# Two interleaved sequences: a shorter distance, the modulation rows in the first one's stream, and a plan with paces and pauses

**Profiler page.** One profiled execution on the slowest core, in us unless ns is written; L12 is line 12 of the kernel. 1 busy time (PEld: TensorE's weight loads), 2 busy tenths in 40 slices (PEclk: granted clock), 3 DMA queues, 4 the chain that ended last, 5 costly groups with the idle time before them and its releaser, 6 DMA issues. The chain is left out here.

```text
span 754.4 us, 15891 instructions; the slowest of 8 cores (748.6 to 754.4 us)
## 1 busy us (share of the span) xinstructions
PE 594.6 (79%) x6260; PEld 399.1 (53%) x6260; DVE 472.5 (63%) x1077; ACT 388.6 (52%) x1116; POOL 167.2 (22%) x231
## 2 busy tenths in 40 slices
PE   2878899967867879899998997966878767786746
PEld 2545666645543455566565674554554445454533
DVE  2374777764976767567566567865783775585632
ACT  1335777843322344673663863635737726764622
POOL 0112121011016205105225000421431242241000
PEclk9989999988988989999999998996999997999997
DMA  8900000000000000000000000020020020020000
GB/s 217 311 4 2 1 3 2 2 1 1 2 0 1 0 1 1 2 3 1 2 2 0 2 2 1 1 50 1 2 50 1 1 50 1 2 50 1 16 1 14
DMA packets 6071, 15.19 MB, mean 20 GB/s; under 512 B 941, under 2 KB 3373, under 8 KB 5486
## 3 DMA queue, kind: packets, MB, share of 16 engines
q1 hardware_dynamic: 5998, 14.18, 6.7%
HBM read 9.99 MB, written 0.52 MB: 14 GB/s over the span
## 5 line engine op out<-in xcount | busy, mean ns | idle before, releaser
L845 ACT ACTIVATE s_probs<-ps,s_nm 128x384 f32<-128x384 f32 (+3 forms) x256 | 134.1, 532 | 67.1 <-DVE s_nm L1135 65.6
L1135 DVE TENSOR_REDUCE s_nm<-ps 128x1 f32<-128x384 f32 (+3 forms) x256 | 112.7, 481 | 46.9 <-PE ps L493 46.8
L489 PE MATMUL ps<-s_k,s_q 64*128 64x384 f32 (+3 forms) x512 | 101.7, 487 | 2.8 <-ACT s_q L905 1.5
L575 PE MATMUL ps<-s_turn,s_v 128*32 128x128 f32 (+1 forms) x1280 | 92.0, 282 | 13.6 <-DVE s_turn L1152 13.0
L1152 DVE COPY s_turn<-ps 128x512 f32<-128x512 f32 (+1 forms) x112 | 68.5, 611 | 52.1 <-PE ps L530 50.3
L530 PE MATMUL ps<-ident,s_probs 64*128 64x64 f32 x1536 | 73.3, 232 | 31.6 <-ACT s_probs L845 31.3
L530 PEld LDWEIGHTS ps<-ident,s_probs 64*128 64x128 f32 x1536 | 58.9, 141 | 63.5 <-issue 60.3
L865 ACT COPY s_turn<-ps 128x512 f32<-128x512 f32 (+1 forms) x112 | 58.9, 525 | 55.8 <-PE ps L530 55.3
L575 PEld LDWEIGHTS ps<-s_turn,s_v 128*32 128x32 f32 (+1 forms) x1280 | 67.4, 125 | 25.0 <-ACT s_turn L865 10.8
L1004 POOL COPY s_blank<-s_sums 128x512 f32<-128x512 f32 x32 | 19.6, 612 | 215.1 <-DVE s_sums L1100 215.1
L1015 POOL TENSOR_TENSOR s_o<-s_turn 128x256 f32<-128x256 f32 x64 | 48.8, 784 | 73.5 <-DVE s_turn L1192 73.4
(11 more groups left out here) (167 smaller groups left out, 1019.6 us busy)
## 6 DMA issues: line engine op xcount, KB each, us to landing
s_o<-s_v SPq DMA_DIRECT2D x4, 512.0 KB, 4.4
w1qkv<-in_w1qkv_dram SPq DMA_DIRECT2D x1, 1536.0 KB, 10.5
wqkv<-in_wqkv_dram SPq DMA_DIRECT2D x1, 1536.0 KB, 14.0
s_o<-s_v SPq DMA_DIRECT2D x4, 384.0 KB, 6.0
s_o<-in_wmod_dram SPq DMA_DIRECT2D x2, 384.0 KB, 5.5
gw<-in_gw_dram SPq DMA_DIRECT2D x1, 682.0 KB, 16.7
s_k<-in_masks_dram SPq DMA_DIRECT2D x1, 544.0 KB, 10.0
s_x<-in_x_dram SPq DMA_DIRECT2D x2, 256.0 KB, 10.2
```

The lines of the kernel that those rows point to most:

```text
L489: pe.matmul(st.bank(e)[:, at:at + n], st.q[half, to_q, qt * P:(qt + 1) * P], st.k[half, tile, 0:n], start=True, stop=False)
L575: ins = pe.matmul(st.bank(2)[rows:rows + A.out, qt * P:(qt + 1) * P], v, part, start=(kt == 0), stop=(kt == qt))
L845: ins = act.activation(st.probs[:, 2 * (k % 2) + e, at:at + width], st.bank(e)[:, at:at + width], ACT.Exp, bias=st.nm[:, col:col + 1], sca ...
L1135: ins = dve.tensor_reduce(st.nm[:, col:col + 1], st.bank(e)[:, at:at + n], AX.X, ALU.max, negate=True)
```

**Starting point.**

| what | value |
|---|---|
| device time, three runs | 757.92, 766.24, 767.7 us (median 766.24) |
| the profiled execution | 756.24 us, its span 754.4 us (slowest core) |
| spans of the cores | 748.6 to 754.4 us |
| mean granted TensorE clock, two dies | 0.934, 0.939 |
| TensorE busy | 594.6 us (79%) |
| VectorE (DVE) busy | 472.5 us (63%) |
| ScalarE (ACT) busy | 388.6 us (52%) |
| GpSimd (POOL) busy | 167.2 us (22%) |

**Computes.**

```python
mod = (_silu(L0_c) @ L0_wmod).reshape(L0_c.shape[0], 6, 1, -1)
sa, ca, ga, sb, cb, gb = (mod[:, 0], mod[:, 1], mod[:, 2], mod[:, 3], mod[:, 4], mod[:, 5])
ga = (2 * (ga >= 0) - 1) * jnp.maximum(jnp.abs(ga), 0.25)
...
h = _layernorm(x, axis=-1) * (1 + ca) + sa
x = x + ga * _L0_attn_ref(h, ...)      # 8 heads, two softmaxes of width 16 each, their difference
h = _layernorm(x, axis=-1) * (1 + cb) + sb
x = x + gb * _L0_ffn_ref(h, ...)       # picks 1 of 64 units in each of 8 blocks
...
x = x + ga * _L1_attn_ref(h, ...)      # 16 heads of 64, rotary, causal
h = _layernorm(x, axis=-1) * (1 + cb) + sb
x = x + gb * _L1_ffn_ref(h, ...)       # 2 layers: shifted tokens, window 64 attention, gated MLP
```

**Modification.** The distance becomes 16.8 us. The paces inside a pair step of the attention are shifted by some tenths. Each sequence gets a table that gives each stage a pace (a factor on its planned length) and a pause ahead of it, and every planned time is sent through that table. The rows of the modulation are written in the stream of the first sequence, inside its first attention, and the second sequence waits for five of the steps on `s_gate` instead of for all of them.

```diff
-BEHIND = 36.0
+BEHIND = 16.80
...
     def evict(self, k):
-        return self.turn(k) + 0.8
+        return self.turn(k) + 1.01
...
     def keep(self, c):
-        return self.mix(c) + 0.7
+        return self.mix(c) + 0.82
...
-WIDE = Pace(4.8, (0.75, 1.4), (1.55, 2.35), 3.3, 3.3, 7.2)
-NARROW = Pace(6.2, (1.5, 2.2), (2.3, 4.2), 7.55, 6.2, 10.4)
+WIDE = Pace(4.8, (0.30, 1.40), (1.55, 2.35), 3.43, 3.30, 7.38)
+NARROW = Pace(6.2, (1.50, 2.20), (2.30, 4.20), 7.29, 6.20, 10.71)
...
+PACES = [
+    {
+        "mod": (1.034, 0.0), "norm0": (1.0, 0.0), "qkv0": (0.713, 0.0), "att0": (1.0, 0.0), "end0": (1.028, 0.0), "norm1": (1.0, 0.0),
+        "ffn0": (1.238, 0.0), "norm2": (1.0, 0.0), "proj1": (1.0, 2.39), "att1": (1.0, 0.0), "proj2": (1.0, 0.0), "att2": (1.0, 0.32),
+        "rest": (1.0, 0.0), "norm3": (1.0, 0.0), "shift0": (0.896, 0.0), "proj3": (0.938, 0.0), "att3": (1.0, -0.0), "tail0": (1.0, 0.0),
+        "norm4": (1.098, 0.0), "gate0": (1.0, -0.0), "shift1": (1.018, 0.0), "proj4": (1.0, 0.0), "att4": (1.0, 0.0), "tail1": (1.134, 1.46),
+        "norm5": (1.0, 0.45), "gate1": (1.0, 0.0),
+    },
+    {
+        "mod": (1.031, 0.0), "norm0": (1.0, 0.0), "qkv0": (0.713, 0.0), "att0": (1.0, 0.0), "end0": (1.028, 0.0), "norm1": (1.0, 0.0),
+        "ffn0": (1.238, 0.0), "norm2": (1.0, 0.0), "proj1": (1.0, 2.39), "att1": (1.0, 0.0), "proj2": (1.0, 0.0), "att2": (1.0, 0.32),
+        "rest": (1.0, -0.0), "norm3": (0.958, 0.0), "shift0": (0.896, 0.0), "proj3": (0.938, 0.0), "att3": (1.0, -0.0), "tail0": (1.321, 0.0),
+        "norm4": (1.0, 0.0), "gate0": (0.854, -0.0), "shift1": (1.018, 0.0), "proj4": (1.0, 0.0), "att4": (1.0, 0.0), "tail1": (1.0, 1.46),
+        "norm5": (1.0, 0.0), "gate1": (1.0, 0.0),
+    },
+]
+
+
+def side_by_side(paces):
+
+    table, at = [], 0.0
+    names = sorted(AT, key=AT.get)
+    for name, after in zip(names, names[1:] + [None]):
+        pace, pause = paces.get(name, (1.0, 0.0))
+        at += pause
+        table.append((AT[name], at, pace))
+        at += pace * (AT[after] - AT[name]) if after else 0.0
+    return table
...
+def planned(s, at):
+    start, begins, pace = [row for row in SIDE_BY_SIDE[s] if row[0] <= at or row[0] == 0.0][-1]
+    return begins + pace * (at - start)
+
+
+def timed(s, steps):
+    for at in steps:
+        yield planned(s, at)
...
-    for _ in merged(*streams, behind=BEHIND):
+    for _ in merged(*[timed(s, p) for s, p in enumerate(streams)], behind=BEHIND):
...
-        def pe_mod_rows(pe, b):
+        def pe_mod_rows(pe, at):
+            for b in range(B):
+                yield at + 0.65 + 0.6 * b
...
         def pe_stream(pe, st):
-            if st.s:
-                for b in range(B):
-                    yield AT["att0"] + (0.65, 5.5)[b] - BEHIND
-                    pe_mod_rows(pe, b)
             yield AT["norm0"] + NORM[3]
             if st.s:
-                pe.wait_ge(s_gate, GATED)
+                pe.wait_ge(s_gate, 3 + 2)
...
-            yield from pe_pair_attention(pe, st, PAIR0, 0, AT["att0"])
+            attention = pe_pair_attention(pe, st, PAIR0, 0, AT["att0"])
+            yield from attention if st.s else merged(attention, pe_mod_rows(pe, AT["att0"]))
...
-        def dve_mod_rows(dve):
+        def dve_mod_rows(dve, at):
-            slot = lambda n: AT["att0"] + WIDE.step * n + 2.1 - BEHIND
+            slot = lambda n: at + WIDE.step * (n - 2)
...
-            yield AT["mod"]
+            yield slot(4) + 2.5
...
         def dve_stream(dve, st):
-            if st.s:
-                yield from dve_mod_rows(dve)
...
-            yield from attention if st.s else merged(attention, dve_lambda(dve, AT["att0"] + 2.1))
+            yield from attention if st.s else merged(attention, dve_lambda(dve, AT["att0"] + 2.1), dve_mod_rows(dve, AT["att0"] + 2.1))
```

More of the change, by code:

```diff
@@ L224 @@
 AT = stage_starts()
+PACES = [
+    {
[5 rows of a table added]
+    },
+    {
[5 rows of a table added]
+    },
[9 more added lines that the diff above has]
+    return table
+SIDE_BY_SIDE = [side_by_side(p) for p in PACES]
+def planned(s, at):
[4 more added lines that the diff above has]
+        yield planned(s, at)
 def merged(*parts, behind=0.0):
@@ L669, in pe_project @@
             return merged(pe_project_qk(pe, st, r, k, q, tail_of, T, at), pe_project_v(pe, st, r, v, T, at), pe_project_turn(pe, st, r, tail_of, T, at))
-        def pe_mod_rows(pe, b):
[L672 to L675, removed]
+        def pe_mod_rows(pe, at):
+            for b in range(B):
+                yield at + 0.65 + 0.6 * b
+                for n, (l, seg) in enumerate(((0, 2), (0, 5), (1, 2), (1, 5), (1, 3), (1, 4))):
+                    to = ps[:, 3 + b, n * D:(n + 1) * D] if n < 4 else ps[:, 5, (2 * b + n - 4) * D:(2 * b + n - 3) * D]
+                    ins = pe.matmul(to, cT[:, l, b:b + 1].to_broadcast([P, P]), wmod[l][:, seg * D:(seg + 1) * D], start=True, stop=True)
+                ins.then_inc(s_mod, 1)
         def pe_ffn0(pe, st, at):
```

**Forecast.** TensorE was taken as nearest its limit, 82% busy in two middle stretches, DVE next. The terms 6.3 + 2.8 + 8 - 3 = 14 us, off a start of 761, gave 747 us, 8 times in 10 between 730 and 766.

**After the run.** The edit saved 4.9% of the run time.

| | before | the whole change |
|---|---|---|
| median device time | 766.62 us (757.92 to 767.7, 4 runs) | 723.16 us (717.71 to 727.43, 4 runs) |
| ratio | | 0.9512, 95% interval 0.9453 to 0.957 |
| profiled execution, slowest core | 754.4 us | 718.8 us |
| mean over the 8 cores: span = TensorE busy + idle | 752.2 = 595.2 + 157.1 | 713.7 = 582.4 + 131.3 |

The kernel became 4.9% faster. The ratio leaves out executions in which some cores were slowed down, which is why it is nearer to 1 than the ratio of the two medians. In the later comparisons the kernel before had medians of 757.8 to 759.0 us, and against 758 us a ratio of 0.9512 is 37 us. The last row adds up part 1 of each core's page: the span, the busy time of TensorE, and the difference, its idle time.

The account below looks back on a forecast made before the run.

Parts of the forecast that it names:

- Less time alone at the ends: Where one sequence runs alone: the smaller distance saves 6.3 us at the tail and 2.8 us at the start.
- DVE-heavy stages that meet: Short DVE-heavy stages of both sequences meet more often, as from 200 to 220 us: 3 us taken off.
- The moved rows: Modulation rows move to the first sequence's stream: the same instructions, no gain by themselves.
- The new order: New paces reorder every in-order queue: 8 us won back of TensorE's two largest waits, without a row of its own.
- two waits of TensorE: TensorE's two largest waits, 21.7 and 12.3 us, of which 8 us were to be won back.
- The rival, stages of one kind that block their queues: Like stages coincide, unready head instructions block queues, the waits' 34 us double: about 785 us; slower by over 2%: 0.11.

**Why the prediction was right in direction and wrong in size.**

The prediction was 747 us (730 to 766), a gain of 14 us from 761 us, added up from four terms. Measured were 723.16 us, a gain of 37 us (ratio 0.9512, on 758 us). The start was 3 us too high as well: in the later comparisons the kernel before had medians of 757.8 to 759.0 us. By experiments that added one part after the other, the distance gave 12.9 us, the constants within the pair step 10.5 us, the table of paces and pauses 10.7 us and the moved modulation rows some 3 us.

- **Less time alone at the ends: 9.1 us forecast. Right in its terms.** The sum had 14.5 us less idle time of TensorE at the ends and 5.4 us more in the shared part. With the rows moved, going from a distance of 36.0 to 16.8 us took 13.5 us from the ends and put 6.0 us into the shared part, in the mean of the eight cores. The kernel gained more than those 7.5 us, 756.25 to 744.04 us, as TensorE's busy time also fell, by 4.2 us, which the sum did not have.
- **DVE-heavy stages that meet: 3 us taken off. No such cost was seen.** From 200 to 220 us TensorE was busy 14.8 us in the whole change against 13.3 before, and the 6.0 us above hold whatever such meetings cost, where 5.4 us were forecast without them.
- **The moved rows: no gain forecast.** They gave 0.4%, with an interval of 0.1 to 0.7%, so the term was right but for some 3 us.
- **The new order: 8 us, an estimate. This is the step that failed.** At a distance of 16.8 us the constants and the table together gave 21.2 us (ratio 0.9791 to 0.9512): 19.5 us less idle time of TensorE (150.8 to 131.3 us in the mean of the cores) and 5.8 us less busy time (588.2 to 582.4 us). The term was read from two waits of TensorE, 34.0 us together, of which about a quarter was to come back. They fell to 13.8 us, but they were no measure of the order. The greater of them, transposes that wait for exponentials, fell over the whole span from 30.2 to 13.6 us with the distance alone, while the kernel lost only 7.5 us of idle time in all; the new order then took only 2.1 us more from it (to 11.5 us), and at the old distance it left it at 31.7 us. The stock to draw on was all of TensorE's idle time in the shared part, 123.3 us with the distance alone, not its two longest entries. And TensorE's own busy time stood in the sum at nothing, though with the table alone it fell by 8.0 us.
- **The rival, stages of one kind that block their queues, 785 us. It did not happen.** The two waits that were to double fell. One combination did lose: with the new constants and table at the old distance of 36.0 us the kernel took 767.3 us, 1.5 points more than with the old plan there. But that was not blocking: the idle time was 160.1 us against 158.3, and the busy time rose by 11.4 us (592.4 to 603.8), at a mean granted clock of 0.911 against 0.942.

So the prediction had the mechanism of the distance right. The two waits that it gave to the new order did fall to less than half, but the distance did that.

The main cause of the outcome, then: in the mean of the eight cores TensorE stood idle 25.8 us less (157.1 to 131.3 us), 14.9 us of that in the time that a sequence runs alone and 10.9 us in the shared part, and was busy 12.8 us less (595.2 to 582.4 us) for the same products. The distance made nearly all of the first (13.5 us when tried by itself). At the new distance the constants and the table took 18.8 us of idle time out of the shared part (123.3 to 104.5 us); at the old distance they cost 1.5 points.

Which single constant carries the constants' 10 us is open. Two were tried alone: the score maximum planned 0.45 us earlier gave 744.49 us, the back transposes (those of the summed result) planned behind the other sequence's scores 748.23 us, against 744.04 us with neither and 734.68 us with all. What was left over are the places of the probabilities' transposes, of the copies that empty them, of the products behind these and of the copies of their sums; they were not tried singly. Nor is it shown why the table's early and late entries pay only together: with the early ones alone the kernel took 751.14 us, with those and the distance held at 16.80 us in the local layers 742.06 us, with none 734.68 us and with all 723.16 us. And it is not shown why the same products take less busy time in one order than in another.

**What to carry to other kernels.**

Split the span into time in which one stream runs alone and time that is shared, and count the idle time of the limiting engine in each. Moving two streams together is then a sum of two terms, which came out here at 13.5 us less and 6.0 us more, against 14.5 and 5.4 forecast.

The gain of a new order can't be read from the longest waits. Time that goes in front of one instruction can come back in front of others: 12.9 us went in front of the back transposes here, and 5.4 us of idle time in all. Count the idle time of the products alone, too: together with that of the weight loads, which overlap them, the same place showed 32.6 us. Give a new order a wide range, bounded by the whole idle time of the shared part, and leave room for the busy time, which moved by up to 11.4 us between orders of the same products.

A plan and a distance are one setting: the same constants and table gave 2.8 points at 16.8 us (0.9791 to 0.9512) and cost 1.5 at 36.0. A shift of 0.28 us in the local layers moved the time from 742.1 to 751.1 us. So parts of such a change that are tried or kept singly can cost time.

**What was not expected of the hardware.**

The granted clock of TensorE (full speed, 1.0, is 2.4 GHz, the lower level 1.2 GHz) can weigh as much as the waits. It differs between orders of the same work (0.942 and 0.911 in the mean of the cores at the distance of 36.0 us, with the old plan and with the new one) and between cores of one die. Four cores of one die ran one program in 725.1 to 744.1 us, and the two slow ones had a granted clock of 0.76 in the second local layer where another had 0.93. On one of them the products there took 18.0 us longer and the idle time was shorter (29.1 against 34.1 us), so the lower clock there did not follow more standing still. Before that stretch this core had already been at 0.93 where the other had 0.97, with 269.4 and 263.1 us busy of 315.1 and 311.5. What made the clock fall on these cores is open.

In the time that a sequence runs alone at the end, where TensorE is busy 11.2 of 21.0 us, the whole change has 0.77, and before had 0.87 with 23.6 of 43.3 us. The Trainium skill, page "TensorE: Matmul & The Clock Gate", section "What's actually happening", says that "the default state is throttled, and activity releases the throttle". The rows of that last stretch agree (busy 53% at 0.77, against 93% busy at 1.00 from 300 to 400 us); the two slow cores do not fit it, since they were busy 82% of their slow stretch and the fast one 77% of the same stage.
